# A graph block on one core: the third pair's own order on VectorE, and the first pair's distance sides on GpSimd

## The chip, the core and the metric

The kernel runs on one NeuronCore of a Trainium2 chip. TensorE (PE in the profile, PEld its weight loads) multiplies, VectorE (DVE), ScalarE (ACT) and GpSimd (POOL) work elementwise, SyncE (SP) issues most of the transfers. Each engine runs its own instructions strictly in the order in which they are written, and semaphores order them between engines. The metric is the device time of one execution in microseconds; before the change it is 313.42 us, the median of 3 runs (313.35 to 313.43).

## What is computed

64 graphs of 128 nodes with 128 features, `x[64, 128, 128]`, with adjacency matrices `adj`. Shortened from the reference:

```python
h = relu(layernorm(x))
xc = transpose(h)                                   # features x nodes
c = relu(bn1(conv1d(xc, conv1_w)))                  # 1 tap
c = bn2(conv1d(c, conv2_w, pad=8))                  # 17 taps
x_conv = transpose(relu(c + xc))
s = h @ w_se.T + b_se                               # 3 numbers a node
dist = sq[:, :, None] + sq[:, None, :] - 2 * s @ s.T    # sq = sum(s * s)
x_nmp = (exp(-dist) * adj) @ relu(h @ w_msg.T + b_msg)
gi = [x_conv, x_nmp] @ w_ih.T + b_ih
gh = h @ w_hh.T + b_hh
r, z = sigmoid(gi_r + gh_r), sigmoid(gi_z + gh_z)
n = tanh(gi_n + r * gh_n)
out = x + (1 - z) * n + z * h
```

The convolution runs over the 128 nodes of each graph.

## The kernel before

The graphs are worked on in eight groups of eight, called **pairs** (two halves of four graphs, k = 0 and 1), numbered from 0: the first pair is 0, the third is 2, the fourth is 3. The order is written by hand, engine by engine, as a list of calls of small helpers. While the convolution and the gates of pair s run, the stages ahead of them are done for pair t = s + 1: norm, transposition of h, first convolution, messages, distances, aggregation. An `iteration(s)` exists on every engine; the first pair has an order of its own on all of them (`first_pair`), and the second on VectorE (`second_pair`). Before the change the third pair uses VectorE's general `iteration`.

Products in full precision are made of a high and a low part of each operand: w_hi, w_lo for weights, h_hi, h_lo, a_hi, a_lo, conv_hi, conv_lo, nmp_hi, nmp_lo for data. Each such product is three matmuls (lines 1248 to 1250, in the gates 1382 to 1384). ScalarE makes the high part, VectorE the low part (line 999 for the weights).

The 17-tap convolution is done by parity and phase as nine products, in the order g, g0, g1, a, a0, a1, b, b0, b1. TensorE's order in `iteration(s)` is: transpositions of h of pair t (line 1303), g, g0, messages of t (1332), first convolution of t's half 0, g1, its half 1, a, a0 with the **distance transpositions** of t in it (1345), a1 with the **distance products** of t in it (1355), b, b0, b1; then for graphs 0 to 3 the hidden and the convolution gate products, the aggregation of t (1375), and the gates of graphs 4 to 7. The product a0 needs `t_ready`, which VectorE's **common part** sets (`common_part`, line 906), because it overwrites the bank that the common part reads.

On VectorE, with the names used below:

- `n_gate_in(s, u)` (lines 946, 952): the argument of the n gate of a unit of two graphs, u = 0 to 3. It waits for ScalarE's `gates_rz(s, u)` (591). ScalarE's `gate_seed` (586) of a later graph waits for it.
- `z_times_h`, `add_x`, `z_times_n`, `result` (964, 971, 981, 988): the end of a half of a pair; `z_side` is the first two, `n_side` the last two. `z_times_h` waits for ScalarE's rows of h, `h_nodes` (477), and `h_nodes` of a pair waits for the `result` of the pair ahead, whose buffer it takes.
- `messages(t)` (842), `dist_sides(t)` (851 to 878): the latter makes, in 14 small instructions, the two sides of the distance product as bf16 parts, so that one bf16 product with a contraction over 27 gives dist.
- `residual`, `parity_part`, `conv_out`, `conv_low` (917, 922, 933, 940): what follows the convolution's products. ScalarE's `conv_high` stands between the last two, and the convolution gate products wait for `conv_low`.

In the first pair VectorE also makes the low parts of the nine weight groups (`weights_low`), differences of taps (`odd_differences`, line 1007, `second_differences`) and the normalization columns (`norm_columns`), and TensorE's products wait for the weights one after the other. GpSimd has little to do: the power for the norms (402) with a product behind it (406), some bias work and three small loads.

## Time and profile before

| | us |
|---|---|
| median of 3 runs | 313.42 |
| the profiled execution | 314.59 |
| its span in the profile | 312.6 |
| TensorE busy (matmuls) | 289.3 |
| VectorE busy | 268.5 |
| ScalarE busy | 228.3 |
| GpSimd busy | 24.8 |

Times in the profile are microseconds from the span's start. A line of a timeline gives the start of an instruction or of a run of alike ones, how long it took, engine, line of the kernel, operation, what it writes and reads, the count, and in brackets how long the engine stood idle ahead of it and whose work ended that. A row of a stretch gives the stretch, its length, and for each engine its busy time; PEclk is TensorE's granted clock as a share of full speed. TensorE's products overlap, so the distance between two starts says what one costs. The stretches are cut where a pair's transpositions of h begin: the third pair's from 101.72, the fourth's from 143.38.

### The profile page before, as it was taken

How to read it: one execution, taken by the hardware profiler on the slowest of the kernel's cores; microseconds unless marked ns; L12 is line 12 of the kernel's file. 1: busy time of each engine (PE TensorE's matmuls, PEld its weight loads, DVE VectorE, ACT ScalarE, POOL GpSimd, SP SyncE). 2: the span in 40 equal slices, each digit the busy share in tenths (PEclk: the TensorE clock that was granted, in tenths of full speed). 3: DMA queues.
4: the chain of work that ended last, by engine and by line, in shares of the span. 5: the costliest groups of instructions: out<-in, count | busy, mean ns of one | idle time of the engine just before them, and what ended most of it. 6: DMA issues, size and time to landing. Idle time of an engine off the chain costs nothing.

```text
span 312.6 us, 6221 instructions
## 1 busy us (share of the span) xinstructions
PE 289.3 (93%) x2110; PEld 279.7 (89%) x2110; DVE 268.5 (86%) x657; ACT 228.3 (73%) x438; POOL 24.8 (8%) x34
## 2 busy tenths in 40 slices
PE   7978669989999959999999999999999999999991
PEld 6777569979999849999999999999999999999990
DVE  6799999999897786979999799979997998876465
ACT  1766599798878664789668987698678967758241
POOL 4400400100200000200002000400020000000000
PEclk9999999999999996999999999999999999999998
DMA  6992059293086210663039300951067210011002
GB/s 217 211 222 51 1 140 223 45 206 65 0 175 131 68 36 0 156 153 98 0 88 198 109 15 4 224 128 51 1 154 153 67 34 2 0 30 41 2 0 67
DMA packets 28835, 27.86 MB, mean 89 GB/s; under 512 B 2539, under 2 KB 20469, under 8 KB 28677
## 3 DMA queue, kind: packets, MB, share of 16 engines
q1 hardware_dynamic: 27848, 27.01, 37.1%
q0 software_dynamic: 96, 0.07, 0.5%
q10 hardware_dynamic: 860, 0.40, 0.4%
q8 instruction: 17, 0.28, 0.4%
q14 instruction: 14, 0.11, 0.1%
HBM read 23.27 MB, written 4.19 MB: 88 GB/s over the span
## 4 chain that ended last, share of the span: by engine, by line
PE 66%; DVE 13%; issue 11%; ACT 6%; POOL 3%; DVEq 0%; ACTq 0%; POOLq 0%
PE banks L1248 12%; PE banks L1249 11%; PE banks L1250 11%; PE banks L1383 7%; PE banks L1384 7%; PE banks L1382 7%; PE banks L1375 4%; PE banks L1332 3%; POOL rstd L402 1%; PE banks L1303 1%; PE banks L1355 1%; DVE place L981 1%; DVE place L946 1%; DVE place L971 1%; ACT place L477 1%
## 5 line engine op out<-in xcount | busy, mean ns | idle before, releaser
L1248 PE MATMUL banks<-a_hi,w_hi 128*128 128x248 f32 (+2 forms) x328 | 94.7, 289 | 10.2 <-DVE place L906 3.9
L1250 PE MATMUL banks<-a_hi,w_lo 128*128 128x248 f32 (+2 forms) x328 | 92.2, 281 | 0.0
L1249 PE MATMUL banks<-a_lo,w_hi 128*128 128x248 f32 (+2 forms) x328 | 92.2, 281 | 0.0
L1248 PEld LDWEIGHTS banks<-a_hi,w_hi 128*128 128x128 f32 x328 | 63.0, 192 | 12.7 <-issue 9.6
L1249 PEld LDWEIGHTS banks<-a_lo,w_hi 128*128 128x128 f32 x328 | 63.0, 192 | 0.5
L1250 PEld LDWEIGHTS banks<-a_hi,w_lo 128*128 128x128 f32 x328 | 62.9, 192 | 0.0
L586 ACT ACTIVATE banks<-gate_bias 128x512 f32<-128x512 f32 x64 | 35.2, 599 | 2.9 <-DVE place L952 2.9
L402 POOL TENSOR_TENSOR rstd<-var_eps,halves 128x8 f32<-128x8 f32 (+1 forms) x9 | 15.4, 1716 | 205.4 <-DVE var_eps L792 205.4
L591 ACT ACTIVATE place<-banks 128x512 f32<-128x512 f32 (+1 forms) x33 | 19.1, 581 | 15.7 <-PE banks L1384 12.9
L561 ACT ACTIVATE conv_hi<-place 128x512 fp32r<-128x512 f32 x16 | 16.9, 1145 | 15.6 <-DVE place L933 15.6
L933 DVE SCALAR_TENSOR_TENSOR place<-banks,bn_scale,place 128x256 f32<-128x256 f32 x32 | 14.0, 478 | 9.9 <-PE banks L1250 9.4
L1382 PE MATMUL banks<-w_hi,h_hi 128*128 128x384 f32 x64 | 22.4, 350 | 0.0
L1383 PE MATMUL banks<-w_lo,nmp_hi 128*128 128x384 f32 x64 | 21.7, 340 | 0.0
L1384 PE MATMUL banks<-w_hi,nmp_lo 128*128 128x384 f32 x64 | 21.6, 338 | 0.0
L1382 PE MATMUL banks<-w_hi,nmp_hi 128*128 128x384 f32 x64 | 21.6, 337 | 0.0
L1382 PE MATMUL banks<-w_hi,conv_hi 128*128 128x384 f32 x64 | 21.6, 337 | 0.0
L1383 PE MATMUL banks<-w_lo,conv_hi 128*128 128x384 f32 x64 | 21.6, 337 | 0.0
L1383 PE MATMUL banks<-w_lo,h_hi 128*128 128x384 f32 x64 | 21.6, 337 | 0.0
L1384 PE MATMUL banks<-w_hi,h_lo 128*128 128x384 f32 x64 | 21.6, 337 | 0.0
L1384 PE MATMUL banks<-w_hi,conv_lo 128*128 128x384 f32 x64 | 21.5, 337 | 0.0
L535 ACT ACTIVATE dist_lT<-banks 32x256 bf16<-32x256 bf16 x32 | 12.0, 374 | 11.9 <-PE banks L1345 11.4
L946 DVE SCALAR_TENSOR_TENSOR place<-place,banks 128x256 f32<-128x256 f32 (+1 forms) x33 | 13.5, 409 | 6.4 <-ACT place L591 5.9
(155 smaller groups left out, 703.5 us busy)
## 6 DMA issues: line engine op xcount, KB each, us to landing
adj_in<-in_adj SPq DMA_DIRECT2D x64, 256.0 KB, 6.1
place<-in_x SPq DMA_DIRECT2D x32, 64.0 KB, 2.7
out<-x_slot SPq DMA_DIRECT2D x32, 64.0 KB
out<-place SPq DMA_DIRECT2D x30, 64.0 KB
x_slot<-in_x SPq DMA_DIRECT2D x28, 64.0 KB, 2.3
place<-in_L_gnn_conv_w SPq DMA_DIRECT2D x1, 1088.0 KB, 6.8
place<-in_L_gnn_w_ih SPq DMA_DIRECT2D x1, 384.0 KB, 7.3
x_slot<-in_x ACTq DMA_DIRECT2D x4, 64.0 KB, 2.4
```

Source lines behind the costliest of these rows:

```text
L402: pool.tensor_tensor(rstd[t % 3][:, graphs], var_eps[:, graphs], halves[:, graphs], ALU.pow).then_inc(rstd_ready, 1)
L561: act.activation(by_node(conv_hi[:, half(k)]), conv_f[:, half(k)].rearrange("p (n b) -> p n b", b=GB), ACT.Relu).then_inc(convhi_ready, 1)
L586: act.activation(bank[gate_bank(s, b)][:, :], gate_bias[:, :], ACT.Copy).then_inc(seed_ready, 1)
L591: act.activation(t_rz[:, slots(s, u), :], gate_cols(s, u, RZ_COL, HN_COL), ACT.Tanh, scale=0.5).then_inc(rz_ready, 1)
L933: dve.scalar_tensor_tensor(to, product, bn_scale[:, 1:2], rest, ALU.mult, ALU.add).then_inc(convf_ready, 1)
L946: dve.scalar_tensor_tensor(unit_buf(s, u), t_rz[:, slots(s, u), 0:D], 1.0, gate_cols(s, u, HN_COL, GC), ALU.add, ALU.mult).then_inc(hn_rea ...
L1248: pe.matmul(out, w_hi[:, mat, :], hi, start=start, stop=False)
L1249: pe.matmul(out, w_hi[:, mat, :], lo, start=False, stop=False)
L1250: final = pe.matmul(out, w_lo[:, mat, :], hi, start=False, stop=stop)
L1382: pe.matmul(out, high, w_high, start=False, stop=False, skip_group_check=True)
L1383: pe.matmul(out, high, w_low, start=False, stop=False, skip_group_check=True)
L1384: final = pe.matmul(out, low, w_high, start=False, stop=stop, skip_group_check=True)
```

## The change

It has three parts.

1. **Third pair.** VectorE gets `third_pair()`, a list of its own for s = 2. `n_gate_in(1, 3)` and `h_low(3, ·)` stand ahead of `add_x(1, 0)` and `result(1, 0)` (which ended `second_pair`), the common part stands directly behind the messages, and the four instructions that finish half 1 of pair 1 are spread behind it. On ScalarE `h_nodes(1, 1)` moves ahead of `gate_n(1, 1)`, and `h_nodes(2, 1)` from ahead of `conv_high(2, ·)` to the end of the pair, behind `x_normed(4, 1)`.
2. **First pair's distance sides and second normalization columns go to GpSimd** (`dist_sides(0)`, `norm_columns()`): 21 instructions in place of VectorE's 14, since broadcast copies and the reduction are written out, and three for the columns. TensorE's wait for the sides is on a semaphore of its own in the first pair.
3. **Order in the first pair.** TensorE's distance transpositions stand behind a0 instead of ahead of a, its distance products behind a1 instead of behind a; ScalarE makes the high weights of a0 and a1 ahead of copying the transposed sides out.

The core of the diff:

```diff
@@ GpSimd
+            def dist_sides(t):
+                e = ms_b[:, :, D:D + NSE]
+                pool.wait_ge(dve_const, DVE_CONSTS)
+                pool.wait_ge(msb_ready, 3 * (t + 1))
...
+                pool.tensor_tensor(s_sq[:, :, :], e, e, ALU.mult).then_inc(ssq_ready, 1)
+                pool.tensor_copy(emb[:, :, 0:NSE], e).then_inc(emb_ready, 1)
...
+                for k in range(3):
+                    pool.tensor_copy(dist_l[:, :, k * EMB:(k + 1) * EMB], emb_part[:, :, 0, :]).then_inc(first_in_ready, 1)
...
+            norm_columns()
+            dist_sides(0)
             norm_rstd(2, 1, slice(0, PB))
@@ ScalarE, first pair
-                dist_sides_out(0)
                 weights_high("a0")
                 weights_high("a1")
+                dist_sides_out(0)
                 weights_high("b")
@@ ScalarE, iteration
+                if s == 2:
+                    h_nodes(s - 1, 1)
                 gate_n(s - 1, 1)
...
-                if s == 2:
-                    h_nodes(s - 1, 1)
...
-                    h_nodes(s, 1)
+                    if s > 2:
+                        h_nodes(s, 1)
                     conv_high(s, 0)
...
                         x_normed(s + 2, 1)
+                    if s == 2:
+                        h_nodes(s, 1)
                 gates_rz(s, 2)
@@ VectorE, first pair
                 messages(0)
-                norm_columns(1)
                 weights_low("g0")
                 weights_low("g1")
                 odd_differences(0)
-                dist_sides(0)
                 weights_low("a")
@@ VectorE, second and third pair
                 n_gate_in(1, 2)
+
+            def third_pair():
+                n_gate_in(1, 3)
+                h_low(3, 0)
+                h_low(3, 1)
                 add_x(1, 0)
                 result(1, 0)
+                messages(3)
+                common_part(2)
+                dist_sides(3)
+                residual(2, 0)
+                residual(2, 1)
+                parity_part(2, 0)
+                phase_sums(3)
+                z_times_h(1, 1)
+                conv_out(2, 0, 0)
...
+                conv_out(2, 1, 1)
+                z_times_n(1, 1)
+                x_moments(5, 5 * PB, slice(0, PB))
+                conv_low(2, 0)
+                conv_low(2, 1)
+                add_x(1, 1)
+                result(1, 1)
+                n_gate_in(2, 0)
...
@@ TensorE, first pair
-                dist_transposes(0)
                 conv2_product(0, "a")
-                distances(0, 0)
-                distances(0, 1)
                 gru_transposes(0)
                 gru_transposes(1)
                 conv2_product(0, "a0")
+                dist_transposes(0)
                 conv2_product(0, "a1")
+                distances(0, 0)
+                distances(0, 1)
                 conv2_product(0, "b")
```

What this does to the order at three places (names as in the profile, with buffer numbers; `place` is one large buffer that holds most of the later data; behind line 420 the lines of the new kernel are moved by 53 to 55, TensorE's by some 95).

VectorE where the third pair begins, before, from the gate input of pair 1's last unit to the first instruction of the sides:

```order
L971 SCALAR_TENSOR_TENSOR place<-place,x_slot1 128x512 [waits zh_ready]
L988 SCALAR_TENSOR_TENSOR x_slot1<-place 128x512 [waits zx_ready,zn_ready]
L946 SCALAR_TENSOR_TENSOR place<-place,banks2 128x256 [waits y_ready,rz_ready]
L952 SCALAR_TENSOR_TENSOR place<-place,banks2 128x256 [waits hn_ready]
L810 TENSOR_TENSOR h_lo1<-x_norm,h_hi1 128x512 [waits hhi_ready,hg_ready] x2
L964 SCALAR_TENSOR_TENSOR place<-place 128x512 [waits nodes_ready,rz_ready]
L971 SCALAR_TENSOR_TENSOR place<-place,x_slot1 128x512 [waits zh_ready]
L981 SCALAR_TENSOR_TENSOR place<-place 128x512 [waits ngate_ready]
L988 SCALAR_TENSOR_TENSOR x_slot1<-place 128x512 [waits zx_ready,zn_ready]
L842 TENSOR_TENSOR ms_b<-banks1,bias_row 128x396 [waits msg_done,nmp_done]
L842 TENSOR_TENSOR ms_b<-banks1,bias_row 128x396 [waits msg_done]
L842 TENSOR_TENSOR ms_b<-banks2,bias_row 128x264 [waits msg_done]
```

and now, with the waits of each:

```order
L1001 SCALAR_TENSOR_TENSOR place<-place,banks2 128x256 [waits y_ready,rz_ready]
L1007 SCALAR_TENSOR_TENSOR place<-place,banks2 128x256 [waits hn_ready]
L865 TENSOR_TENSOR h_lo1<-x_norm,h_hi1 128x512 [waits hhi_ready,hg_ready] x2
L1026 SCALAR_TENSOR_TENSOR place<-place,x_slot1 128x512 [waits zh_ready]
L1043 SCALAR_TENSOR_TENSOR x_slot1<-place 128x512 [waits zx_ready,zn_ready]
L897 TENSOR_TENSOR ms_b<-banks1,bias_row 128x396 [waits msg_done,nmp_done]
L897 TENSOR_TENSOR ms_b<-banks1,bias_row 128x396 [waits msg_done]
L897 TENSOR_TENSOR ms_b<-banks2,bias_row 128x264 [waits msg_done]
L961 SCALAR_TENSOR_TENSOR place<-banks0,bn_scale,place 128x512 [waits h_added,gs_ready,g1_done]
L906 TENSOR_TENSOR s_sq<-ms_b 128x24 [waits distT_done,msb_ready]
```

The two instructions on x_slot1 of half 0 that stood ahead of the gate input now follow h_lo; the four of half 1 are gone from here, and the common part (`banks0,bn_scale,place`) stands ahead of `s_sq`.

ScalarE in the third pair, before, from the seeds of graphs 0 to 3 (`banks<-gate_bias`) to the seeds of the later ones and `x_norm`; `place<-place,norm_bias2` are the rows of h:

```order
L586 ACTIVATE banks1<-gate_bias 128x512 x2
L586 ACTIVATE banks2<-gate_bias 128x512 x2
L477 ACTIVATE place<-place,norm_bias2,rstd2 128x128 x4
L561 ACTIVATE conv_hi<-place 128x128x4 x2
L517 ACTIVATE a1_hi<-a1_f 128x10x132
L523 ACTIVATE a1_hi<-a1_f 128x8x128
L591 ACTIVATE place<-banks1 128x512
L591 ACTIVATE place<-banks2 128x512
L586 ACTIVATE banks1<-gate_bias 128x512 x2
L466 ACTIVATE x_norm<-x_slot0,norm_bias1,rstd1 128x128 x4
L586 ACTIVATE banks2<-gate_bias 128x512 x2
```

and now:

```order
L639 ACTIVATE banks1<-gate_bias 128x512 x2
L639 ACTIVATE banks2<-gate_bias 128x512 x2
L614 ACTIVATE conv_hi<-place 128x128x4 x2
L570 ACTIVATE a1_hi<-a1_f 128x10x132
L576 ACTIVATE a1_hi<-a1_f 128x8x128
L644 ACTIVATE place<-banks1 128x512
L644 ACTIVATE place<-banks2 128x512
L639 ACTIVATE banks1<-gate_bias 128x512 x2
L519 ACTIVATE x_norm<-x_slot0,norm_bias1,rstd1 128x128 x4
L639 ACTIVATE banks2<-gate_bias 128x512 x2
L650 ACTIVATE place<-place 128x512
```

The rows of h of half 1 are gone from between the seeds and conv_hi; they follow further on, between the second `x_norm` and the gates of the third unit.

VectorE in the first pair, before, behind the messages:

```order
L842 TENSOR_TENSOR ms_b<-banks1,bias_row 128x264
L1048 TENSOR_TENSOR bn_scale<-vcol,bn_rstd 128x1
L1050 TENSOR_TENSOR bn_ms<-vcol,bn_scale 128x1
L1052 TENSOR_TENSOR bn_shift<-vcol,bn_ms 128x1
L999 TENSOR_TENSOR w_lo<-place,w_hi 128x512
L999 TENSOR_TENSOR w_lo<-place,w_hi 128x640
L1007 TENSOR_TENSOR place<-place 128x1024
L851 TENSOR_TENSOR s_sq<-ms_b 128x24
L852 COPY emb<-ms_b 128x8x3
```

and now:

```order
L897 TENSOR_TENSOR ms_b<-banks1,bias_row 128x264
L1054 TENSOR_TENSOR w_lo<-place,w_hi 128x512
L1054 TENSOR_TENSOR w_lo<-place,w_hi 128x640
L1062 TENSOR_TENSOR place<-place 128x1024
L1054 TENSOR_TENSOR w_lo<-place,w_hi 128x512
L1083 TENSOR_TENSOR place<-place 128x512
L1086 TENSOR_TENSOR place<-place 128x4x128
L890 TENSOR_TENSOR a1_lo<-a1_f,a1_hi 128x8x128
L961 SCALAR_TENSOR_TENSOR place<-banks0,bn_scale,place 128x512
```

The three columns and the sides are gone; the low weights g0, g1, the odd differences and the low weights a follow on each other.

## Rows read from the trace of the kernel before

**Rows 1.** Stretches: length; busy PE, PEld, DVE, ACT, POOL (count); granted clock; DMA share, GB/s.
```profile
30.00:38.00 8.00, 5.21 (x41) 4.92 (x42) 7.65 (x23) 3.42 (x9) 3.29 (x3) 1.00 0.00 1
101.72:143.38 41.66, 37.10 (x256) 36.12 (x255) 34.09 (x79) 29.31 (x58) 2.17 (x2) 0.92 0.35 86
115.00:120.00 5.00, 3.10 (x16) 3.04 (x17) 4.93 (x18) 1.98 (x5) 0.00 (x0) 0.62 0.00 0
143.38:177.27 33.89, 33.88 (x257) 33.27 (x256) 30.80 (x74) 27.67 (x53) 2.18 (x2) 1.00 0.40 97
```

**Rows 2.** TensorE, third pair: start, us, engine, line, operation, count, [idle before, releaser].
```profile
116.90 0.55 PE L1248 MATMUL banks<-a_hi,w_hi 128*128 128x256 f32 x1 [3.90 <-DVE place L906]
...
122.71 0.76 PE L1355 MATMUL banks<-dist_rT,dist_lT 128*128 128x128 bf16 x8
```

**Rows 3.** VectorE's timeline in the third pair.
```profile
104.70 0.68 DVE L971 SCALAR_TENSOR_TENSOR place<-place,x_slot 128x512 f32<-128x512 f32 x1
...
106.10 0.41 DVE L946 SCALAR_TENSOR_TENSOR place<-place,banks 128x256 f32<-128x256 f32 x1
...
110.23 0.69 DVE L964 SCALAR_TENSOR_TENSOR place<-place 128x512 f32<-128x512 f32 x1 [2.06 <-ACT place L477]
...
112.90 1.38 DVE L842 TENSOR_TENSOR ms_b<-banks,bias_row 128x396 f32<-128x396 f32 x3
...
114.31 0.18 DVE L851 TENSOR_TENSOR s_sq<-ms_b 128x24 f32<-128x24 f32 x1
...
116.01 0.74 DVE L906 SCALAR_TENSOR_TENSOR place<-banks,bn_scale,place 128x512 f32<-128x512 f32 x1
```

**Rows 4.** TensorE's timeline in the fourth pair.
```profile
153.44 0.36 PE L1248 MATMUL banks<-a_hi,w_hi 128*128 128x256 f32 x1
...
156.74 0.61 PE L1355 MATMUL banks<-dist_rT,dist_lT 128*128 128x128 bf16 x8
...
167.06 0.34 PE L1382 MATMUL banks<-w_hi,conv_hi 128*128 128x384 f32 x1
```

**Rows 5.** VectorE's timeline in the fourth pair.
```profile
143.28 0.41 DVE L946 SCALAR_TENSOR_TENSOR place<-place,banks 128x256 f32<-128x256 f32 x1
...
150.85 0.18 DVE L851 TENSOR_TENSOR s_sq<-ms_b 128x24 f32<-128x24 f32 x1
...
164.89 2.18 DVE L940 SCALAR_TENSOR_TENSOR conv_lo<-place,conv_hi 128x512 fp32r<-128x512 f32 x2
```

**Rows 6.** ScalarE's timeline: rows of h in the third pair, end of the fourth.
```profile
126.34 1.64 ACT L477 ACTIVATE place<-place,norm_bias,rstd 128x128 f32<-128x128 f32 x4
...
169.86 1.11 ACT L586 ACTIVATE banks<-gate_bias 128x512 f32<-128x512 f32 x2
...
176.51 0.58 ACT L591 ACTIVATE place<-banks 128x512 f32<-128x512 f32 x1
```

**Rows 7.** TensorE's timeline in the first pair, ahead of product a1.
```profile
33.29 0.36 PE L1248 MATMUL banks<-a_hi,w_hi 128*128 128x256 f32 x1 [1.25 <-DVE w_lo L999]
```

**Rows 8.** VectorE's timeline in the first pair.
```profile
20.83 0.15 DVE L1048 TENSOR_TENSOR bn_scale<-vcol,bn_rstd 128x1 f32<-128x1 f32 x1
...
23.76 0.18 DVE L851 TENSOR_TENSOR s_sq<-ms_b 128x24 f32<-128x24 f32 x1
...
25.46 0.69 DVE L999 TENSOR_TENSOR w_lo<-place,w_hi 128x512 fp32r<-128x512 f32 x1
```

**Rows 9.** ScalarE's timeline in the first pair: high part of weights a.
```profile
24.09 0.61 ACT L451 ACTIVATE w_hi<-place 128x512 fp32r<-128x512 f32 x1
```

**Rows 10.** GpSimd's timeline, three times the same instruction.
```profile
62.80 0.20 POOL L406 TENSOR_TENSOR norm_bias<-neg_mean,rstd 128x8 f32<-128x8 f32 x1
...
166.60 0.54 POOL L406 TENSOR_TENSOR norm_bias<-neg_mean,rstd 128x8 f32<-128x8 f32 x1
...
201.45 0.97 POOL L406 TENSOR_TENSOR norm_bias<-neg_mean,rstd 128x8 f32<-128x8 f32 x1
```

**Rows 11.** VectorE's timeline beside the last of these.
```profile
198.78 2.14 DVE L940 SCALAR_TENSOR_TENSOR conv_lo<-place,conv_hi 128x512 fp32r<-128x512 f32 x2
```

More of the change, by code:

```diff
@@ L419, in _, with norm_columns @@
                 pool.tensor_tensor(bn_rstd[:, col], bn_rstd[:, col], halves[:, col], ALU.pow).then_inc(bn_rstd_ready, 1)
+            def norm_columns():
+                col = slice(1, 2)
+                pool.wait_ge(bn_rstd_ready, 4)
+                pool.wait_ge(bn_chain, 3)
+                pool.tensor_tensor(bn_scale[:, col], vcol[:, 4:5], bn_rstd[:, col], ALU.mult).then_inc(bn_chain, 1)
+                pool.wait_ge(bn_chain, 4)
+                pool.tensor_tensor(bn_ms[:, col], vcol[:, 6:7], bn_scale[:, col], ALU.mult).then_inc(bn_chain, 1)
+                pool.wait_ge(bn_chain, 5)
+                pool.tensor_tensor(bn_shift[:, col], vcol[:, 5:6], bn_ms[:, col], ALU.subtract).then_inc(bn_chain, 1)
@@ new lines, in dist_sides @@
+            def dist_sides(t):
+                e = ms_b[:, :, D:D + NSE]
+                pool.wait_ge(dve_const, DVE_CONSTS)
+                pool.wait_ge(msb_ready, 3 * (t + 1))
+                wait(pool, distT_done, t)
+                pool.tensor_tensor(s_sq[:, :, :], e, e, ALU.mult).then_inc(ssq_ready, 1)
+                pool.tensor_copy(emb[:, :, 0:NSE], e).then_inc(emb_ready, 1)
+                pool.wait_ge(ssq_ready, t + 1)
+                pool.tensor_tensor(s_sq[:, :, 0], s_sq[:, :, 0], s_sq[:, :, 1], ALU.add).then_inc(two_ready, 1)
+                pool.wait_ge(two_ready, t + 1)
+                pool.tensor_tensor(emb[:, :, NSE], s_sq[:, :, 0], s_sq[:, :, 2], ALU.add).then_inc(emb_ready, 1)
+                pool.wait_ge(emb_ready, 2 * (t + 1))
+                pool.tensor_copy(emb_part[:, :, 0, :], emb[:, :, :]).then_inc(part_ready, 1)
+                pool.wait_ge(part_ready, 3 * t + 1)
+                pool.tensor_tensor(emb_rest[:, :, :], emb[:, :, :], emb_part[:, :, 0, :], ALU.subtract
+                                   ).then_inc(rest_ready, 1)
+                for k in range(3):
+                    pool.tensor_copy(dist_l[:, :, k * EMB:(k + 1) * EMB], emb_part[:, :, 0, :]).then_inc(first_in_ready, 1)
+                pool.wait_ge(rest_ready, t + 1)
+                pool.tensor_copy(emb_part[:, :, 1, :], emb_rest[:, :, :]).then_inc(part_ready, 1)
+                pool.wait_ge(part_ready, 3 * t + 2)
+                pool.tensor_tensor(emb_part[:, :, 2, :], emb_rest[:, :, :], emb_part[:, :, 1, :], ALU.subtract
+                                   ).then_inc(part_ready, 1)
+                for k in range(3, 5):
+                    pool.tensor_copy(dist_l[:, :, k * EMB:(k + 1) * EMB], emb_part[:, :, 1, :]).then_inc(first_in_ready, 1)
+                right = dist_r[:, :, 0:6 * EMB].rearrange("n b (k e) -> n b k e", k=6)
+                for k, part in ((3, 0), (4, 1), (5, 0)):
+                    pool.tensor_scalar(right[:, :, k, 0:NSE], emb_part[:, :, part, 0:NSE], 2.0, None, ALU.mult
+                                       ).then_inc(first_in_ready, 1)
+                pool.wait_ge(part_ready, 3 * (t + 1))
+                pool.tensor_copy(dist_l[:, :, 5 * EMB:6 * EMB], emb_part[:, :, 2, :]).then_inc(first_in_ready, 1)
+                for part in range(3):
+                    pool.tensor_scalar(right[:, :, part, 0:NSE], emb_part[:, :, part, 0:NSE], 2.0, None, ALU.mult
+                                       ).then_inc(first_in_ready, 1)
+                pool.tensor_scalar(dist_r[:, :, ONE_SLOT:ONE_SLOT + 3], emb_part[:, :, :, NSE], -1.0, None, ALU.mult
+                                   ).then_inc(first_in_ready, 1)
@@ L1178, in second_pair @@
                 n_gate_in(1, 2)
+            def third_pair():
+                n_gate_in(1, 3)
+                h_low(3, 0)
+                h_low(3, 1)
                 add_x(1, 0)
                 result(1, 0)
+                messages(3)
[7 more added lines that the diff above has]
+                conv_out(2, 0, 0)
+                conv_out(2, 0, 1)
+                adj_transposed(3, 0)
+                adj_transposed(3, 1)
+                masked_edges(3, 0)
+                masked_edges(3, 1)
+                x_stats(4, 0)
+                x_stats(4, 1)
+                parity_part(2, 1)
+                conv_out(2, 1, 0)
+                conv_out(2, 1, 1)
[6 more added lines that the diff above has]
+                n_gate_in(2, 0)
+                n_gate_in(2, 1)
+                a1_low_sums(3)
+                a1_low_phases(3)
+                z_side(2, 0)
+                nmp_low(3, 0)
+                n_side(2, 0)
+                nmp_low(3, 1)
+                n_gate_in(2, 2)
             def iteration(s):
@@ L1232, in _ @@
             second_pair()
-            for s in range(2, NP):
+            third_pair()
+            for s in range(3, NP):
                 iteration(s)
```

9 lines of the change are left out of this document (7 added, 2 removed).

## The prediction

> **What bounds the kernel now.** I read the busy times by stretch first, then TensorE's waits, then VectorE and ScalarE around the longest of them. From the fourth pair on a pair takes 33.89 us and TensorE is busy for 33.88 of it: nothing but fewer products would shorten it. The third pair takes 41.66 us, 7.77 more, for the same products; the granted clock is 0.92 over it and 0.62 around 115 to 120 us [rows 1]. So time is to be had in the third pair, and in the first, where TensorE also stands.
>
> In the third pair TensorE waits 3.90 us ahead of the product a0 for VectorE's common part (line 906), which it cannot start without. After that wait its clock is at the lower of its two levels (1.2 instead of 2.4 GHz) for a while: from a0's first product to the distance products it needs 122.71 - 116.90 = 5.81 us [rows 2], where the fourth pair needs 156.74 - 153.44 = 3.30 for the same [rows 4]. So 3.90 us of the excess are wait, 2.51 clock, and 1.36 small waits ahead of a0.
>
> Why the common part is late is seen in VectorE's rows [rows 3]: two instructions that finish half of pair 1 (104.70 to 106.10, 1.40 us), then the gate input and h's low parts, an idle 2.06 us behind ScalarE's rows of h (line 477), four instructions for the other half of pair 1 (110.23 to 112.90, 2.67), the messages (1.41), the sides of the distances (114.31 to 116.01, 1.70), and only then the common part.
>
> **The third pair's new order.** VectorE starts the gate input at 104.70 instead of 106.10. That and h's low parts take 110.23 - 2.06 - 106.10 = 2.07, to 106.8; the two instructions that were ahead of it take 1.40, to 108.2; the messages 1.41, to 109.6. The idle time is gone, since z_times_h(1,1), which waited for ScalarE, now stands behind the phase sums; ScalarE makes the rows of h before gate_n instead of behind it. Then the common part needs only the product g1. TensorE, whose inputs come up to 1.40 sooner, reaches a0 as in the fourth pair, 153.44 - 143.38 = 10.06 after the pair's begin (the window's edge in [rows 1]), at 101.72 + 10.06 = 111.8; g1 is done about 2 us ahead of that, at 109.7 (between them lie a convolution and the product a; an estimate). The common part runs 109.8 to 110.5. So a0 no longer waits and the clock has no reason to fall. The distance sides end at 112.2, ahead of the distance products at 101.72 + 13.36 = 115.1.
>
> What is late next? **First the convolution's output.** In the fourth pair VectorE needs 164.89 - 150.85 = 14.04 from the distance sides to conv_low [rows 5], the common part included. Here the same chain begins at 109.8 and carries two more instructions, z_times_h(1,1) and z_times_n(1,1), a quarter of 2.67 each, 1.33 together. conv_low starts at 125.2, and its first half is there 2.18/2 later, at 126.3. TensorE wants it 167.06 - 143.38 = 23.68 after the begin, at 125.4 [rows 4]. That is a new wait of about 0.95 us.
>
> **Then ScalarE at the pair's end.** conv_low ends at 125.2 + 2.18 = 127.4, add_x and result of pair 1 take 1.40, the gate input some 0.85 (two instructions of 0.41 and what lies between), and the seed of graph 4 follows at 129.7. From that seed to the gates of the third unit ScalarE needs 176.51 - 169.86 = 6.65 in the fourth pair [rows 6]; now h_nodes(2,1) stands ahead of them, 1.64. It was moved there because it waits for that result; where it stood before, ScalarE had time for it. The gates come at 129.7 + 6.65 + 1.6 = 138.0, and VectorE's n_gate_in(2,2) at 138.5. TensorE is done with the pair at 101.72 + 33.89 + 0.95 = 136.6. In the fourth pair's begin these two stand the other way round: n_gate_in 0.10 ahead of the pair (143.28 [rows 5]), and a0 10.16 behind n_gate_in. So a0 of the fourth pair starts between 138.5 + 10.16 = 148.7, if VectorE needs all of it, and 148.1, if it catches up some 0.5 us in which it now waits for TensorE's last unit. I take 148.3; TensorE alone would be there at 136.6 + 10.06 = 146.7, so this is a second new wait, of 1.6 us. Before, that a0 started at 153.44. From here the orders are the same, so **the third pair gains 153.44 - 148.3 = 5.1 us**, 7.77 at most.
>
> **The first pair.** VectorE loses three column instructions of about 0.15 and the distance sides (23.76 to 25.46, 1.70), 2.15 together [rows 8]. Not all of it counts: weights_low a, which would start at 25.46 - 2.15 = 23.3, needs ScalarE's high part, which begins behind the odd differences at 24.09 before [rows 9], 0.45 sooner now, and lasts 0.61: 24.25. So VectorE waits 1.0 there and is 1.15 ahead from then on. TensorE's waits in this pair end with VectorE's weights (a1 starts at 33.29 after 1.25 us [rows 7]), so all of it comes 1.15 sooner, 32.1 for a1. ScalarE's swap keeps a0 and a1 from queueing behind the distance sides. The distance transpositions now lie in TensorE's 1.25 us ahead of a1, at no cost, and the distance products ahead of b, where it waits for weights again. Two queues are passed: on GpSimd the power for pair 1's norm stands behind the sides now, and it is wanted when VectorE's statistics of that pair end, shortly after 31; on SP the stores of pair 1's second half wait for a result that comes at 128.8 instead of 112.9, and behind them the load of pair 5, which is wanted in the fourth pair, some 20 us later.
>
> GpSimd does the sides in 21 instructions behind the messages, from 21.0 (VectorE goes on at 20.83 [rows 8]). To cost nothing they have to be done by about 31.5: a1 starts at 32.1, and ScalarE needs the transposed sides for some 2 us before it makes b's weights. That is 0.50 us each. No row shows these instructions on GpSimd. The nearest: one on 128x8 takes 0.20 at 62.80, while VectorE reads one operand; the same takes 0.54 at 166.60 and ends at 167.14, right behind VectorE's conv_low (164.89 + 2.18 = 167.07 [rows 5]); behind a longer one 0.97 [rows 10]. So a GpSimd instruction waits for a VectorE instruction with two operands in SBUF. With 0.20 each they end at 25.2, with 0.54 at 32.3, with 0.97 at 41.4. I take 30.5: VectorE stands idle for 1.0 at 23.3 and runs the common part and the statistics, with one such operand, inside the stretch, so only about half of them are held up. Gain 1.15; at 0.54 each 0.35.
>
> Sum: 5.1 + 1.15 = 6.25. The profiled execution took 314.59 (span 312.6), 1.17 over the median of 313.42; it would take 308.3, and the median 307.2.
>
> **The Trainium skill on the shared port.** The Trainium skill (SBUF — State Buffer, "Who interferes with whom") says that a VectorE instruction with two SBUF inputs and a GpSimd instruction that reads SBUF exclude each other for a whole instruction, whoever comes first. For GpSimd's side the rows above agree. For VectorE's side they do not show it: the conv_low pair beside which GpSimd's 0.54 ran took 2.18, and the one at 198.78, behind whose end the 0.97 came, 2.14 [rows 5, 10, 11].
>
> **The rivals.** (1) *GpSimd too slow: slower than before.* Every GpSimd instruction waits for the end of a long one. It decides from 21 x + 21.0 - 31.5 = 6.25, x = 0.80 us each; at 0.97 TensorE stands 9.9 us before a1 and b, and the median is 313.4 + 9.9 - 6.25 = 317.1. Against it: VectorE runs dry itself once b's weights are missing, and then nothing holds GpSimd up. (2) *VectorE is held up in turn.* Some 13 GpSimd instructions fall between 21.0 and 28.8, each making a VectorE instruction wait its 0.20: 2.6 us on the chain of weights, a loss of 1.45 instead of the gain. 313.4 - 5.1 + 1.45 = 309.8. Against it speak 2.18 and 2.14. That mechanism is the skill's exclusive pair, by the section named above. (3) *The clock falls again* in the fourth pair's wait of 1.6 us: 2.5 more, 309.7. Against it: 30 to 38 us holds a wait of 1.25 at a clock of 1.00 [rows 1, 7]. (4) *All cover holds*, VectorE and ScalarE catch up before either new wait: 313.4 - 7.77 - 1.15 = 304.5. Against it: VectorE is busy for 34.09 us in the third pair [rows 1], more than the 33.89 that TensorE needs. (5) *The wait only moves*: conv_low or the fourth pair's a0 waits as long as a0 did, 312.3. (6) Both parts cancel, within 0.2%, about what a measurement of this kernel can tell from no change.
>
> **How the numbers follow.** Forecast 0.49 (306.2 to 308.4); rivals (1) 0.07, (2) 0.10, (3) 0.10, (4) 0.12, (5) 0.07, (6) 0.05. Faster 0.49 + 0.10 + 0.10 + 0.12 + 0.07 = 0.88, same 0.05, slower 0.07. A range from 304.3 to 310.2 leaves out (1), (5) and (6), 0.19.
>
> **What would show it.** Right: no wait for the common part in the third pair, clock 1.00 there; a wait near 0.95 before the convolution's gate products and one near 1.6 before a0 of the fourth pair, behind h_nodes(2,1) on ScalarE; the first pair's a1 at 32.1 and GpSimd's sides done by 31.5. Wrong: TensorE waiting for the distance sides in the first pair, weights_low instructions longer than before, or a lower clock around 147 us.

## The result, and the profile after

The changed kernel takes 307.81 us (307.75 to 307.88), beside 313.41 us for the kernel before on the same chip; the ratio is 0.9822, with a 95% interval from 0.9805 to 0.9839: 5.60 us, or 1.8%. The forecast was 307.2 us, a gain of 6.25. The profiled execution of the changed kernel took 307.88 us (span 305.9), practically its median, while the profiled one of before lay 1.17 us over its own. By the two spans the gain is 312.6 - 305.9 = 6.7 us. Where these 1.1 us between 6.7 and 5.6 lie is the main finding below.

ScalarE's lines stand 53 higher than before, VectorE's 55, TensorE's 93 to 96 (the common part is now line 961, the products' first line 1341, gate products 1478).

The stretches of the changed kernel, columns as in [rows 1]: the first pair's middle, the third pair with one stretch inside it, the fourth with one inside it, the fifth.

```profile
30.00:38.00 8.00, 5.99 (x57) 5.62 (x55) 7.65 (x21) 6.24 (x16) 4.09 (x7) 1.00 0.00 1
100.83:135.50 34.67, 33.95 (x257) 33.14 (x256) 33.34 (x78) 27.69 (x55) 2.60 (x2) 1.00 0.46 107
115.00:120.00 5.00, 5.00 (x46) 5.00 (x45) 4.96 (x10) 2.59 (x6) 0.00 (x0) 1.00 0.29 77
135.50:170.61 35.11, 33.97 (x257) 33.29 (x255) 30.88 (x75) 28.89 (x57) 2.17 (x2) 1.00 0.37 86
145.00:150.00 5.00, 3.87 (x34) 3.51 (x32) 4.93 (x18) 2.79 (x7) 0.00 (x0) 1.00 0.00 0
170.61:204.50 33.89, 33.88 (x256) 33.29 (x255) 30.74 (x74) 27.68 (x53) 3.56 (x2) 1.00 0.41 97
```

The third pair now takes 34.67 us instead of 41.66, 6.99 less, at a clock of 1.00 instead of 0.92. The fourth takes 35.11 instead of 33.89: 1.22 are given back there. The third begins at 100.83 instead of 101.72, which is the first pair's 0.89. Together 0.89 + 6.99 - 1.22 = 6.66.

TensorE's timeline of the changed kernel, first pair (to 35.74), third and fourth, columns as in [rows 2]:

```profile
29.13 0.36 PE L1341 MATMUL banks<-a_hi,w_hi 128*128 128x256 f32 x1 [0.94 <-DVE w_lo L1054]
...
30.94 0.23 PE L1441 MATMUL banks<-ident_b,dist_l 128*128 128x128 bf16 x1
...
32.35 0.35 PE L1341 MATMUL banks<-a_hi,w_hi 128*128 128x256 f32 x1 [1.02 <-DVE w_lo L1054]
...
110.83 0.28 PE L1341 MATMUL banks<-a_hi,w_hi 128*128 128x256 f32 x1
...
125.21 0.41 PE L1478 MATMUL banks<-w_hi,conv_hi 128*128 128x384 f32 x1 [0.71 <-DVE conv_lo L995]
...
146.77 0.36 PE L1341 MATMUL banks<-a_hi,w_hi 128*128 128x256 f32 x1 [1.13 <-DVE place L961]
```

a0 of the third pair starts 10.00 us after the pair's begin without a wait; in [rows 2] it stood 15.18 behind the begin. The two new waits are there: 0.71 us ahead of the gate products for conv_low, 1.13 us ahead of the fourth pair's a0 for its common part.

VectorE's timeline, the chain that leads to both:

```profile
108.93 0.75 DVE L961 SCALAR_TENSOR_TENSOR place<-banks,bn_scale,place 128x512 f32<-128x512 f32 x1 [0.37 <-PE banks L1343]
...
124.00 2.10 DVE L995 SCALAR_TENSOR_TENSOR conv_lo<-place,conv_hi 128x512 fp32r<-128x512 f32 x2
...
137.11 0.42 DVE L1001 SCALAR_TENSOR_TENSOR place<-place,banks 128x256 f32<-128x256 f32 x1 [1.42 <-ACT place L644]
...
145.88 0.74 DVE L961 SCALAR_TENSOR_TENSOR place<-banks,bn_scale,place 128x512 f32<-128x512 f32 x1
```

And ScalarE's, from the seeds (line 639) over the rows of h that were moved there (line 530) to the gates (line 644) for which VectorE waits 1.42 us:

```profile
128.30 1.12 ACT L639 ACTIVATE banks<-gate_bias 128x512 f32<-128x512 f32 x2
...
134.96 1.64 ACT L530 ACTIVATE place<-place,norm_bias,rstd 128x128 f32<-128x128 f32 x4
136.50 1.06 ACT L644 ACTIVATE place<-banks 128x512 f32<-128x512 f32 x2
```

In the first pair VectorE now waits for a's high weights, made by ScalarE:

```profile
24.38 0.69 DVE L1054 TENSOR_TENSOR w_lo<-place,w_hi 128x512 fp32r<-128x512 f32 x1 [0.90 <-ACT w_hi L504]
```

GpSimd's timeline of the first pair's sides, from the first to the last of 21 instructions:

```profile
21.16 2.41 POOL L439 TENSOR_TENSOR s_sq<-ms_b 128x24 f32<-128x24 f32 x1 [5.47 <-DVE ms_b L897]
23.52 0.19 POOL L440 COPY emb<-ms_b 128x24 f32<-128x24 f32 x1
...
26.51 1.20 POOL L453 CAST emb_part<-emb_rest 128x32 bf16<-128x32 f32 x1
...
30.60 0.28 POOL L468 TENSOR_SCALAR dist_r<-emb_part 128x24 bf16<-128x24 bf16 x1
```

### The profile page after: what moved, and what is told of

It reads as the page before. It is cut to its first block, busy times and chain, and to the rows that moved or that the text cites. A ratio compares the mean times of both kernels' runs of the same rounds, so it can differ in the third digit from the quotient of the medians.

```text
span 305.9 us, 6229 instructions
## 1 busy us (share of the span) xinstructions
PE 285.8 (93%) x2110; PEld 276.6 (90%) x2110; DVE 266.0 (87%) x640; ACT 228.0 (75%) x438; POOL 36.6 (12%) x58
## 4 chain that ended last, share of the span: by engine, by line
PE 48%; DVE 7%; ACT 4%; issue 2%; DVEq 0%; ACTq 0%
PE banks L1341 8%; PE banks L1342 8%; PE banks L1343 8%; PE banks L1479 6%; PE banks L1480 6%; PE banks L1478 6%; PE banks L1471 2%; PE banks L1425 2%; DVE place L1036 1%; PE banks L1396 1%; PE banks L1451 1%; ACT x_norm L519 1%; DVE place L1026 1%; DVE conv_lo L995 1%; DVE place L1019 1%
## 5 line engine op out<-in xcount | busy, mean ns | idle before, releaser
L1341 PE MATMUL banks<-a_hi,w_hi 128*128 128x248 f32 (+2 forms) x328 | 93.4, 285 | 7.1 <-DVE w_lo L1054 2.9
L1343 PE MATMUL banks<-a_hi,w_lo 128*128 128x248 f32 (+2 forms) x328 | 91.1, 278 | 0.0
L1342 PE MATMUL banks<-a_lo,w_hi 128*128 128x248 f32 (+2 forms) x328 | 91.1, 278 | 0.0
L1341 PEld LDWEIGHTS banks<-a_hi,w_hi 128*128 128x128 f32 x328 | 61.8, 189 | 9.5 <-issue 7.4
L1342 PEld LDWEIGHTS banks<-a_lo,w_hi 128*128 128x128 f32 x328 | 61.9, 189 | 0.5
L1343 PEld LDWEIGHTS banks<-a_hi,w_lo 128*128 128x128 f32 x328 | 61.8, 188 | 0.0
L405 POOL TENSOR_TENSOR rstd<-var_eps,halves 128x8 f32<-128x8 f32 (+1 forms) x9 | 17.0, 1893 | 182.3 <-DVE var_eps L847 182.3
```

The source lines that it names most:

```text
L405: pool.tensor_tensor(rstd[t % 3][:, graphs], var_eps[:, graphs], halves[:, graphs], ALU.pow).then_inc(rstd_ready, 1)
L1341: pe.matmul(out, w_hi[:, mat, :], hi, start=start, stop=False)
L1342: pe.matmul(out, w_hi[:, mat, :], lo, start=False, stop=False)
L1343: final = pe.matmul(out, w_lo[:, mat, :], hi, start=False, stop=stop)
```

## The experiments

Times are medians; the kernel before, run beside each group, had 314.09, 313.50, 313.40 and 313.96 us.

### Each half alone

The third pair's part alone is the kernel before with

```
+            def third_pair(): ...          (VectorE, as in the change)
-            for s in range(2, NP):
+            third_pair()
+            for s in range(3, NP):
...
+                if s == 2:
+                    h_nodes(s - 1, 1)      (ScalarE, ahead of gate_n)
...
+                    if s == 2:
+                        h_nodes(s, 1)      (ScalarE, at the pair's end)
```

> The third pair's part of the change alone: VectorE's own order for that pair, and ScalarE's two moves of the rows of h. The first pair is as in the kernel before. Theory (the two parts do not touch each other): the third pair gives back about 4.7 us of the 5.60 us that the whole change gained, so 308.7 us, with a clock of 1.00 in the third pair, a wait near 0.7 us ahead of the convolution's gate products and one near 1.1 us ahead of the fourth pair's a0. Rival (the parts need each other, for instance because the earlier first pair lets the third start with more of its inputs ready): 309.5 us or more, and a wait for the common part in the third pair.

Measured: 309.02 us (308.76 to 309.07), ratio 0.9837 (0.9817 to 0.9858), 5.1 us less than the kernel before. TensorE waits 0.67 us for conv_low and 1.16 us for the fourth pair's common part, and for nothing else from 100 to 170 us. The part does not need the other.

The first pair's part alone is the changed kernel with the third pair's order and ScalarE's two moves taken back.

> The first pair's part of the change alone: sides of the distances and norm columns on GpSimd, distance products behind the phase products, ScalarE's weights first. The third pair is as in the kernel before. Theory (what the first pair gains is kept to the end): a1 of the first pair 0.9 to 1.0 us sooner than before, every later pair shifted by the same, 312.5 us. Rival (the gain is eaten by the third pair's wait, whose end hangs on another chain): 313.4 us, the wait of 3.90 us ahead of the third pair's a0 longer by the same 0.9.

Measured: 313.06 us (312.31 to 313.76), ratio 0.9970 (0.9955 to 0.9985), 0.5 to 1.4 us less. The third pair's wait is 3.90 us again and no longer, so the gain passes through it. But look at TensorE behind that wait, from a0 to the distance products:

```profile
115.98 0.55 PE L1298 MATMUL banks<-a_hi,w_hi 128*128 128x256 f32 x1 [3.90 <-DVE place L958]
...
120.61 0.62 PE L1408 MATMUL banks<-dist_rT,dist_lT 128*128 128x128 bf16 x8
```

4.63 us here, 5.81 in [rows 2], 3.30 at the full clock [rows 4]. The same wait of 3.90 us cost 1.33 us of clock in this execution and 2.51 in the profiled one of before: 1.18 apart, the 1.17 by which that one lay over its median.

### The clock by itself

```
+                if s == 2:
+                    pe.wait_ge(gs_ready, s + 1)
+                    for _ in range(28):
+                        pe.matmul(bank[B_CA][:, VC:VC + 128], ident[:, :], ident[:, :], start=True, stop=True)
                 conv2_product(s, "a")
```

> The kernel before with 28 products of 128x128 (some 3.6 us) that nothing reads, put ahead of the third pair's product a, where TensorE would otherwise stand for VectorE's common part. a0 can start no sooner, but TensorE does not stand idle. Theory (idling lowers the clock, as in the profiled execution): the clock stays 1.00, a0 to the distance products takes 3.3 us instead of 5.81, 2.5 us less: 310.9 us. Rival 1 (the ordinary runs lose less to the clock than the profiled one, which was 1.17 us over their median): 312.1 us. Rival 2 (the low clock does not come from the idle time): 313.4 us or more, the clock again near 0.6 around 115 to 120 us.

Measured: 314.20 us (314.04 to 314.85), ratio 1.0009 (0.9997 to 1.0022). The number can't decide: the 28 products took

```profile
111.66 6.41 PE L1530 MATMUL banks<-ident 128*128 128x128 f32 x56
...
122.54 0.61 PE L1355 MATMUL banks<-dist_rT,dist_lT 128*128 128x128 bf16 x8
```

(two records each, 0.22 us a product), longer than the wait. The product a followed only at 117.82, so a0 was some 2 us late, and still the distance products began at 122.54 instead of 122.71, since the clock was 1.00 from 100 to 125 us. So the same with 16 products:

> The kernel before with 16 products of 128x128 that nothing reads, put ahead of the third pair's product a. With 28 of them they took 6.2 us instead of 3.6, more than the wait, and a0 came 2.2 us late; 16 take 3.5 us and fit. a0 can start no sooner than before. Theory (idling lowers the clock for a stretch that differs from one execution to the next): no low clock, 1.3 to 2.5 us less than the kernel before, and its runs, which lie between 313.1 and 314.6 us, come close together, near 311.7 us. Rival (the spread of the runs and the low clock have another cause): 313.4 to 314.1 us, with the same spread.

Measured: 312.07 us (311.94 to 312.76), ratio 0.9946 (0.9927 to 0.9966), 1.1 to 2.3 us less. TensorE:

```profile
112.14 3.73 PE L1530 MATMUL banks<-ident 128*128 128x128 f32 x32
...
117.60 0.36 PE L1248 MATMUL banks<-a_hi,w_hi 128*128 128x256 f32 x1 [0.32 <-DVE place L906]
...
120.88 0.61 PE L1355 MATMUL banks<-dist_rT,dist_lT 128*128 128x128 bf16 x8
```

a0 starts 15.18 us behind the pair's begin (102.42 in this execution), exactly as before, and the distance products follow after 3.28 us. Work without any use ahead of a0 makes the kernel faster: in the third pair the low clock comes from the idle time. The runs did not all come together, though: four lie at 311.94 to 312.13, two at 312.70 and 312.76, and one of these two is the profiled one. There the clock fell in the first pair:

```profile
22.00:24.00 2.00, 1.90 (x9) 1.93 (x10) 2.00 (x5) 0.10 (x1) 0.00 (x0) 0.55 1.07 202
24.00:26.00 2.00, 2.00 (x13) 2.00 (x12) 1.90 (x14) 2.00 (x4) 0.00 (x0) 0.60 0.80 140
```

The distance transpositions came at 26.83 instead of 25.61, ScalarE made a0's weights behind them, and the pair ended 0.7 us later. So part of the spread has a second place, in the first pair's old order. TensorE's waits ahead of it, 1.15 and 0.56 us, were the same in the profiled execution of before, whose clock was 1.00 there; what brought it down here is not shown.

### Where the new waits come from

Common part ahead of the sides in the fourth pair as well:

```
+                if s == 3:
+                    common_part(s)
                 if ahead:
                     dist_sides(t)
-                common_part(s)
+                if s != 3:
+                    common_part(s)
```

> The changed kernel with VectorE's common part ahead of the sides of the distances in the fourth pair too. Theory (the fourth pair's a0 waits 1.1 us because VectorE's chain from n_gate_in(2,2) to the common part is late, and 1.70 us of that chain are the sides): a0 starts at TensorE's own 145.6 instead of 146.77, the distance transpositions behind its first two parts then wait some 0.3 us for the sides, and the time falls by 0.8 us to 307.0 us. Rival (the sides are as urgent as the common part, and the wait moves to the distance products, whose inputs ScalarE copies after the transpositions): 307.8 us, with a wait of about 1 us there.

Measured: 307.73 us (307.60 to 307.79), nothing against the changed kernel's 307.8. a0 no longer waits, but two later products do:

```profile
146.56 0.23 PE L1445 MATMUL banks<-ident_b,dist_l 128*128 128x128 bf16 x1 [0.26 <-DVE dist_r L933]
...
152.38 0.39 PE L1345 MATMUL banks<-a_hi,w_hi 128*128 128x256 f32 x1 [0.45 <-DVE place L988]
```

The first was expected, the second (b0, for the first outputs of the convolution) was not. VectorE is late for all of these; its order only chooses which of TensorE's products has to wait.

ScalarE's gates ahead of the moved rows of h:

```
-                    if s == 2:
-                        h_nodes(s, 1)
                 gates_rz(s, 2)
+                if s == 2:
+                    h_nodes(s, 1)
```

> The changed kernel with ScalarE's rows of h of pair 2's second half behind the gates of the third unit instead of ahead of them. Theory of the prediction (the fourth pair's a0 waits because these 1.64 us stand ahead of the gates, and VectorE's chain begins with those gates): the gates come 1.5 us sooner, the wait of 1.13 us goes, 306.7 us. Rival (the gates of the fourth unit, h's columns and VectorE's z_times_h, which needs the rows of h, all still queue behind the same ScalarE work): only some 0.2 us of VectorE's chain come sooner, 307.6 us.

Measured: 307.90 us (307.82 to 308.02), the rival's side. On ScalarE:

```profile
134.90 0.59 ACT L644 ACTIVATE place<-banks 128x512 f32<-128x512 f32 x1
135.37 1.65 ACT L530 ACTIVATE place<-place,norm_bias,rstd 128x128 f32<-128x128 f32 x4
136.92 0.59 ACT L644 ACTIVATE place<-banks 128x512 f32<-128x512 f32 x1
```

The gates of the third unit come 1.60 us sooner (134.90, was 136.50) and VectorE takes its gate input at 135.55 instead of 137.11. Then it waits 1.13 us for the gates of the fourth unit, and the common part stands at 145.84, where it stood at 145.88.

VectorE's two pieces of pair 1 behind conv_low:

```
-                z_times_h(1, 1)                 (behind phase_sums)
-                z_times_n(1, 1)                 (behind conv_out)
                 conv_low(2, 0)
                 conv_low(2, 1)
+                z_times_h(1, 1)
+                z_times_n(1, 1)
```

> The changed kernel with the third pair's z_times_h(1,1) and z_times_n(1,1), 1.33 us of VectorE, behind conv_low instead of ahead of it. The wait of 0.71 us ahead of the convolution's gate products should shrink to 0.1 or nothing in either case. Theory (VectorE has the same work up to the fourth pair's a0, so it gets there no sooner): the wait ahead of that a0 grows from 1.13 to about 1.8 us and the time stays at 307.8 us. Rival (the two waits are separate): the second wait stays near 1.1 us, and the time is 307.1 us.

Measured: 308.78 us (308.57 to 309.08), 1.0 us slower than the changed kernel; neither theory had that. TensorE:

```profile
124.97 0.41 PE L1478 MATMUL banks<-w_hi,conv_hi 128*128 128x384 f32 x1 [0.34 <-DVE conv_lo L995]
...
129.92 0.44 PE L1478 MATMUL banks<-w_hi,h_hi 128*128 128x384 f32 x1 [0.83 <-ACT banks L639]
...
147.76 0.36 PE L1341 MATMUL banks<-a_hi,w_hi 128*128 128x256 f32 x1 [1.26 <-DVE place L961]
```

The wait for conv_low halves, but add_x, result and the gate inputs come 1.0 us later on VectorE. ScalarE's seeds come 1.0 us later too (TensorE has a new wait of 0.83 us for them), and so does everything behind them, down to the fourth pair's common part.

These three fit an unbroken chain from conv_low over VectorE's result, ScalarE's seeds, rows of h, gates and columns of h back to VectorE's h_low, which in the run with the gates first waits another 0.27 us for those columns. In the changed kernel ScalarE is busy without a gap from 128.30 to 143.6 us, and stands idle for 4.80 us ahead of conv_high, up to 122.39. So take work out of the one stretch and put it into the other: the first half of pair 4's normalization, with its statistics made sooner on VectorE (the same calls go from their old places, not shown).

```
 (VectorE)
                 phase_sums(3)
-                z_times_h(1, 1)
+                x_stats(4, 0)
+                x_stats(4, 1)
                 conv_out(2, 0, 0)
                 conv_out(2, 0, 1)
+                x_moments(5, 5 * PB, slice(0, PB))
+                z_times_h(1, 1)
 (ScalarE)
+                        x_normed(s + 2, 0)      (s == 2: ahead of conv_high)
```

> The changed kernel with the statistics of pair 4's input ahead of the third pair's first outputs on VectorE, and with the first half of that pair's normalization on ScalarE in the 4.8 us that ScalarE stands idle ahead of conv_high, instead of in the queue between the seeds and the gates. Theory (in the stretch from the seeds to the fourth pair's begin ScalarE is the bound, busy without a gap from 128.3 to 137.4 us, so any 1.64 us taken out of that queue and put where it idles count): the gates of the third unit come 1.5 us sooner, the wait of 1.13 us ahead of the fourth pair's a0 goes to 0.1 or nothing, 306.8 us. Rival (VectorE, with 34.0 us of work in the pair, is the bound, and the wait stays): 307.8 us; or the statistics hold up the third pair's outputs and b0 waits, 308.5 us.

Measured: 306.80 us (306.73 to 306.89), ratio 0.9784 (0.9770 to 0.9799): as the theory said, and faster than both kernels. The normalization runs at 120.24 on ScalarE, the gates come at 135.13 instead of 136.50, VectorE's common part at 144.76 instead of 145.88, and the wait ahead of the fourth pair's a0 is gone. What is left:

```profile
117.15 0.39 PE L1343 MATMUL banks<-a_hi,w_hi 128*128 128x256 f32 x1 [0.39 <-DVE place L990]
...
125.32 0.41 PE L1480 MATMUL banks<-w_hi,conv_hi 128*128 128x384 f32 x1 [0.27 <-DVE conv_lo L997]
```

To remove these two waits as well, VectorE's order is changed once more; the changed kernel ran beside it:

```
                 x_stats(4, 0)
-                x_stats(4, 1)
                 conv_out(2, 0, 0)
                 conv_out(2, 0, 1)
+                x_stats(4, 1)
                 x_moments(5, 5 * PB, slice(0, PB))
-                z_times_h(1, 1)
...
-                z_times_n(1, 1)
                 conv_low(2, 0)
                 conv_low(2, 1)
-                add_x(1, 1)
-                result(1, 1)
+                z_times_h(1, 1)
+                z_times_n(1, 1)
                 n_gate_in(2, 0)
                 n_gate_in(2, 1)
+                add_x(1, 1)
+                result(1, 1)
```

> The kernel with the early normalization of pair 4, and two more moves on VectorE in the third pair: only half of the statistics stands ahead of the first outputs, and z_times_h(1,1) and z_times_n(1,1) stand behind conv_low, while add_x and result of pair 1 go behind n_gate_in(2,1). Theory (these two gave TensorE a wait of 0.39 us ahead of b0 and most of the 0.27 us ahead of the convolution's gate products; result(1,1) is wanted only at 133.6 us, when ScalarE reaches the rows of h, so it may come later): both waits go, 306.3 us. Rival (the seeds behind n_gate_in, with ScalarE's queue behind them, set the pair's end, so only the waits' place changes): 306.8 us.

> The changed kernel as it is, beside the next one and the kernel before on the same chip. All theories: 307.8 us, its runs within 0.2 us of each other, since it has no stretch at the lower clock; the runs of the kernel before spread from 313.1 to 314.7 us, so that its gain is 5.4 to 6.7 us by single runs.

Measured: the changed kernel 307.85 us (307.76 to 307.92), as expected; the other 307.89 us (307.72 to 308.05), 1.1 us worse than without the last moves. The wait ahead of b0 goes, the one for conv_low is 0.40, and behind them come

```profile
129.19 0.45 PE L1480 MATMUL banks<-w_hi,h_hi 128*128 128x384 f32 x1 [0.21 <-ACT banks L639]
...
137.28 0.63 PE L1398 MATMUL banks<-ident,x_norm 128*128 128x128 f32 x4 [1.07 <-DVE nmp_lo L952]
```

result(1,1) was indeed not urgent, but what stood behind it on VectorE was: nmp_low, for which the fourth pair's first transpositions wait.

### The first pair

Sides and columns on VectorE again, the new orders of TensorE and ScalarE kept:

```
-            norm_columns()                  (GpSimd)
-            dist_sides(0)
...
                 messages(0)
+                norm_columns(1)             (VectorE)
                 weights_low("g0")
                 weights_low("g1")
                 odd_differences(0)
+                dist_sides(0)
```

> The changed kernel with the first pair's sides of the distances and the norm columns on VectorE again, at their old places, but with TensorE's and ScalarE's new orders kept. Theory (the first pair's gain is VectorE's 2.15 us of work, of which 1.0 to 1.15 us count): a1 and everything behind it 1.0 us later, 308.8 us. Rival (the gain comes from the distance products behind the phase products and the weights first on ScalarE): 307.9 us.

Measured: 308.90 us (308.87 to 309.33), 1.05 us over the changed kernel's 307.85; a1 starts at 33.25, about where it stood before [rows 7]. The third pair's part alone, without the two new orders, took 309.02. So the first pair's gain is VectorE's work, and the two new orders bring nothing measurable by themselves; whether the sides on GpSimd need them was not run.

GpSimd made longer:

```
+                for i in range(6):
+                    pool.wait_ge(two_ready, i + 1)
+                    pool.tensor_tensor(s_sq[:, :, 0], emb[:, :, 0], emb[:, :, 1], ALU.add).then_inc(two_ready, 1)
                 pool.wait_ge(part_ready, 3 * (t + 1))
```

> The changed kernel with six more additions on GpSimd inside the first pair's sides of the distances, each waiting for the one before, whose results nothing uses; some 2 us. Theory (the sides, done at 30.9 us, have almost no slack, since TensorE's transpositions stand behind a0, which ends at 31.0, and ScalarE makes b's weights behind the transposed sides): a1 and b come some 1.5 us later, 309.4 us. Rival (TensorE waits about 1.0 us ahead of a1 and of b anyway, and that absorbs most of it): 308.2 us.

Measured: 311.12 us (310.67 to 311.73), 3.3 us more: both expectations were too low. GpSimd's timeline:

```profile
30.32 1.62 POOL L465 TENSOR_TENSOR s_sq<-emb 128x8 f32<-128x8 f32 x6
...
32.07 2.16 POOL L469 TENSOR_SCALAR dist_r<-emb_part 128x24 bf16<-128x24 bf16 x3
...
34.31 0.75 POOL L471 TENSOR_SCALAR dist_r<-emb_part 128x24 bf16<-128x24 bf16 x1
```

The six cost 1.62 us; the four instructions behind them then lay beside VectorE's weights and differences and took 2.16 and 0.75 instead of 0.74 and 0.28. The sides end at 35.06 instead of 30.88. This execution lay 0.7 us behind from the start, so that is 3.5 us of delay. TensorE, at the transpositions, at b and at b0:

```profile
35.11 0.29 PE L1444 MATMUL banks<-ident_b,dist_l 128*128 128x128 bf16 x1 [3.33 <-POOL dist_r L471]
...
39.08 0.35 PE L1344 MATMUL banks<-a_hi,w_hi 128*128 128x256 f32 x1
...
42.92 0.36 PE L1344 MATMUL banks<-a_hi,w_hi 128*128 128x256 f32 x1 [0.88 <-issue]
```

Less the same 0.7, the transpositions are 3.5 us late, but a1 (35.48) is 2.4 and b 2.6 us late: the waits of about 1.0 us that both had for VectorE's weights absorbed the rest, as the rival said. But b0 is 3.0 us late again. ScalarE copies the sides out and then makes b's weights, the normalization and b0's weights without a gap, and VectorE has to wait for both of these weights, 2.51 and 0.30 us. The clock fell as well, to 0.67 from 34 to 36 us and 0.50 from 36 to 38, which made a1 1.2 us longer. That did not hold up b, whose low weights were done only at 38.98.

## Why the prediction was right or wrong

**The third pair's mechanism: right.** The common part starts at 108.93; with the 0.89 of the first pair added, that is 109.82 on the clock of before, forecast 109.8. a0 starts 10.00 us behind the pair's begin, forecast 10.06, without a wait, at a clock of 1.00.

**The step that failed: the last line of the sum.** "The profiled execution took 314.59, 1.17 over the median; it would take 308.3, and the median 307.2" carried the 1.17 us over as if they were the same in both kernels. They were clock: 2.51 us lost behind the wait in that execution, 1.33 in the one of the first pair's part alone, none where TensorE was kept busy. The ordinary runs fit: the lowest of the kernel before, 313.1 to 313.5 beside the 16 products, would be 311.7 to 312.2 without a loss of 1.33, and four of the runs with the 16 products lie at 311.94 to 312.13. The change removes the wait and with it whatever the clock costs, so the excess should have been taken from the gain: 6.25 - 1.17 = 5.1 us, 308.3. The changed kernel bears it out: its profiled execution and its median are 0.07 apart, and its nine runs lie within 0.17 us, while the nine of before beside the last group go from 313.25 to 314.79.

**Two waits, right in place, too long.** conv_low: 0.71 us, forecast 0.95 (its own terms, 126.3 - 125.4, give 0.9). The fourth pair's a0: 1.13, forecast 1.6. From the seeds to the gates the forecast had 6.65 + 1.6 = 8.25 us; measured are 136.50 - 128.30 = 8.20. The seeds themselves came at 128.30 + 0.89 = 129.2, forecast 129.7: VectorE lost some 0.3 us less up to conv_low (124.89 by the same count, forecast 125.2). So the third pair, less what the fourth gives back, gained 6.99 - 1.22 = 5.77 us by the traces, forecast 5.1. This error and the one of the last line have opposite signs: with the last line right the forecast would have been 308.3, with 5.77 in place of 5.1 as well 307.7. That 307.2 came within 0.6 us of the result is in part luck.

**The cause named for the second wait: too narrow.** It is true that 1.64 us of rows of h stand ahead of the gates, but with them behind the gates of the third unit the time stayed the same (307.90). What binds is ScalarE's whole queue from the seeds to h's columns; taking 1.6 us out of that removed the wait (306.80).

**The first pair: right in kind, a little too high.** VectorE waits 0.90 us for a's high weights (forecast 1.0). a1 starts at 32.35, forecast 32.1, and the later pairs come 0.89 sooner, by the runs 1.05 (308.90 against 307.85), forecast 1.15. GpSimd is done at 30.9, forecast 30.5: 9.7 us for 21 instructions, 0.46 each. TensorE's transpositions start at 30.94 without a wait. The deadline of 31.5 was about right: 3.5 us of delay made b0 3.0 us late, so some 0.4 us were left behind 30.88, to about 31.3 (an estimate from the starts in the longer version). Behind that nearly every microsecond counts, as rival (1), GpSimd too slow, assumed: 3.3 us were lost for 3.5 us of delay. What the forecast's deadline left out is ScalarE's work behind b's weights, by which b0 has less slack than a1 and b.

**The rivals.** VectorE was not held up to a degree that counts: the low weights g0 and g1 took 1.41 and the odd differences 1.21 beside GpSimd, 1.42 and 1.22 before; two later differences 0.74 and 0.72 instead of 0.68 and 0.69. The Trainium skill (SBUF — State Buffer, "Who interferes with whom") lets a GpSimd instruction that reads SBUF and a VectorE instruction with two SBUF inputs exclude each other, whoever comes first. For GpSimd the traces agree: its first instruction took 2.41 us, until VectorE's three ran dry, and the next 0.19. For VectorE they show 0.1 us in all. One of the prediction's own readings is off: [rows 11] is not the instruction beside which the 0.97 of [rows 10] ran. It ended at 200.92, and the 0.97 ran from 201.45 beside VectorE's low part of a (line 830), which took 1.52 us there and 1.54 at 166.98; so the reading that VectorE is not held up stands. The clock did not fall in the waits of 1.13 and 0.71 us: 1.00 over the whole third and fourth pair. The wait did not only move, and not all cover held.

## What to carry to other kernels

Where the profiled execution lies over the median, first ask what in it varies; if the change removes just that, the excess vanishes with it: the gain over the median is smaller than the trace says by this excess. When two engines hand a chain to and fro, an order that serves one consumer sooner is paid for by the next (four of the reorderings here gained nothing or lost about 1 us); what paid was moving work out of the stretch in which an engine has no gap into one in which it idles. And work put on a spare engine needs a deadline that follows every consumer behind it, and some slack: here 1.62 us of added instructions ended the sides 3.5 us later, since the ones behind them ran into VectorE's work, and cost 3.3 us.

## What the runs showed of the hardware

- One and the same idle time of 3.90 us ahead of a0 was followed by a lower clock (1.2 instead of 2.4 GHz) that cost 2.51 us in one execution and 1.33 in another; with 16 products that nothing reads in that time the clock stayed at 1.00 and the kernel took 1.1 to 2.3 us less. An idle time of 3.33 us in the first pair was followed by a clock of 0.50 to 0.67 for some 3 us; waits of 0.7 to 1.4 us were followed by 1.00 in the profiled executions of the kernel before and the changed one.
- A GpSimd instruction on 128x24 elements lasted 2.41 us beside three VectorE instructions with two inputs that followed on each other, and a copy of the same size 0.19 us in the gap behind them.
